# Attention scores from float32r high and low parts in two row tiles, with the rows laid out by selection matmuls

### What is the reference?

```python
x = x + _layernorm(_L0_attn_ref(_layernorm(x), w_qkv, b_qkv, w_out, b_out))     # x: (4, 1024, 256) float32
x = x + _layernorm(_L0_ffn_ref(_layernorm(x), topk_idx, topk_weight, gate, up, down))  # 256 tokens, 16 experts
x = x + _layernorm(_L1_attn_ref(_layernorm(x), w_qkv, b_qkv, w_proj, b_proj))
x = x + _layernorm(_L1_ffn_ref(_layernorm(x), weight, bias))                     # binarized weight

# layer 0 attention, 16 heads of 16 dimensions
scores = jnp.einsum('bhqd,bhkd->bhqk', q, k) / math.sqrt(Hd)
scores = scores + causal[None, None]
attn = jax.nn.softmax(scores, axis=-1)
out = jnp.einsum('bhqk,bhkd->bhqd', attn, v)
# layer 1 attention
scores = jnp.einsum('bqhd,bkhd->bhqk', q, k) / hd
bias = slopes[:, None, None] * (pos[None, :] - pos[:, None])[None]
scores = jnp.where(causal[None, None], scores + bias[None], jnp.finfo(scores.dtype).min)
attn = jax.nn.softmax(scores, axis=-1)
```

### Which lines change?

Each product is rounded to float32r by ScalarE (the high part), and VectorE writes the rest, also as float32r (the low part). Matmuls with 0/1 selection matrices place the parts of a head in 48 rows: three blocks of 16, high x high, high x low and low x high. Two heads share the 128 partitions, one in rows 0 to 63 and one in rows 64 to 127, and their score matmuls are row tiles that write to two neighbouring banks. ScalarE and VectorE copy the laid-out rows from PSUM to SBUF and add the rows of ones. Masks are added by bfloat16 matmuls, two per head and diagonal block, in place of the vector instruction with a mask, and the maximum of both banks is one plain reduction. The maxima have two parts, and SyncE issues their two transfers. Maximum scores, probability scores and transposed maxima take turns in one ring of three bank pairs. The scale of the scores is moved into the exponential. The experts' products use two banks in place of three; the selections for the first half of layer 1 stand between experts 16 to 19, and layer 1 makes no scores before its projections are complete.

```diff
-Q_BLOCKS = [0, 1, 2, 0, 1, 0]
-K_BLOCKS = [0, 0, 0, 1, 1, 2]
-Q_RUNS = [(0, 0, 3), (3, 0, 2), (5, 0, 1)]
-K_RUNS = [(0, 0, 3), (3, 1, 2), (5, 2, 1)]
-QK_ROWS = 6 * HD
-MAX_ROW = QK_ROWS
-POS_ROWS = 12
-POS_ROW = MAX_ROW + PARTS
+ROWS = P // 2
+PAIRS = GH // 2
+MAX_ROW, MAX_PARTS = 3 * HD, 2
+TOP_ROWS = MAX_PARTS * GH * CT
+POS_ROW, POS_ROWS = MAX_ROW + MAX_PARTS, 12
+Q_HIGH, Q_LOW, K_HIGH, K_LOW = range(4)
+SELECTED = {Q_HIGH: (0, 1), Q_LOW: (2,), K_HIGH: (0, 2), K_LOW: (1,)}
+SCALE = (0.25, 0.0625)
...
-DEPTH = 3
+SLOTS = 3
+LEAD = 0.4
...
+def pairs_together(columns):
+    return PAIRS if 2 * columns <= C else 1
...
+    def take(s):
+        slot = min(range(SLOTS), key=lambda each: free[each])
+        slot_of[s], before[s], users[slot] = slot, users[slot], s
+        return slot
...
+            masked, _, per, _, _, keys = maximum_units(layer, qc)[s[2]]
+            slot = take(s)
+            pe = at + per * (keys + 2 * masked * masked_keys(layer)) / 2.2e3 + 0.03
+            dve = max(dve, pe + 0.1) + 2 * per * keys / 0.96e3 + 0.065
+            free[slot] = dve + 0.1
...
-            q_dram=[nc.dram_tensor(f"q_parts{layer}", [NG, query_columns(layer) // C, PARTS, HD, GH, C], BF16).ap()
-                    for layer in range(2)],
-            k_dram=nc.dram_tensor("k_parts", [NG, S // C, PARTS, HD, GH, C], BF16).ap(),
...
+            later_keys=[sb(f"later_keys{layer}", [P, 2, masked_keys(layer)], BF16) for layer in range(2)],
+            earlier_queries=sb("earlier_queries", [P, 2, P], BF16),
+            select=sb("select", [P, PAIRS, 4, 2, 4, HD]),
+            place_positions=sb("place_positions", [P, 2, P], BF16),
...
+            kT=sb("kT", [P, NG, PAIRS, S]),
+            scratch=sb("scratch", [P, SCRATCH]),
+            prob=sb("prob", [P, PROBS, PAIRS, 2, C]),
+            tops=sb("tops", [P, most, 2, 2, PAIRS, CT]),
+            rest=sb("rest", [P, most, 2, PAIRS * CT]),
+            topp=sb("topp", [P, most, TOP_ROWS]),
+            topT=sb("topT", [TOP_ROWS, 2, P]),
...
-    def straight(sp, i):
-        u, m = order[i]
-        chunk, here = columns(u, m)
-        if m % 2 == 0:
-            sp.wait_ge(low_done, i + 1)
-            dst = (kT if m >= 2 else qT)[:, 0, chunk, :, here]
-            for block, part in enumerate(K_BLOCKS if m >= 2 else Q_BLOCKS):
-                sp.dma_start(dst[block * HD:(block + 1) * HD], parts[0:64, i, part, 0:width(m)])\
-                    .then_inc(arrived[0][u][0], 16)
-    def store(engine, i):
-        u, m = order[i]
-        chunk, here = columns(u, m)
-        engine.wait_ge(low_done, i + 1)
-        for g in groups(i):
-            half = g % 2
-            dst = (k_dram if m >= 2 else q_dram)[g, chunk, :, :, :, here]
-            engine.dma_start(dst.rearrange("a r j t -> (r j) a t"), parts[64 * half:64 * half + 64, i, :, 0:width(m)])\
-                .then_inc(stored[keys_sem(i)][g], 16)
-    def groups(i):
-        return (2, 3) if order[i][1] % 2 else (1,)
-    def beside(sp, i):
-        straight(sp, i)
-        store(sp, i)
-        if i == 2:
-            load_both(sp, 0)
-    def load_both(sp, i):
-        for earlier in (i, i + 1):
-            for g in groups(earlier):
-                load(sp, earlier, g)
-    def load(engine, i, g):
-        u, m = order[i]
-        chunk, here = columns(u, m)
-        keys = m >= 2
-        before = i // HALF if layer == 0 else (0 if keys else 2) if i >= HALF else 1
-        engine.wait_ge(stored[keys_sem(i)][g], 16 * (before + 1))
-        for first, part, count in (K_RUNS if keys else Q_RUNS):
-            to = slice(first * HD, (first + count) * HD)
-            if keys:
-                ins = engine.dma_start(kT[to, g, u].rearrange("r j t -> r (j t)"),
-                                       k_dram[g, u, part:part + 1].rearrange("a r j t -> a r (j t)")
-                                       .to_broadcast([count, HD, GH * C]))
-            else:
-                ins = engine.dma_start(qT[to, g, chunk, :, here],
-                                       q_dram[g, chunk, part:part + count, :, :, here].rearrange("a r j t -> (a r) j t"))
-            ins.then_inc(arrived[g][u][keys_sem(i)], 16)
+            return slice(u * C, (u + 1) * C)
+        return slice(u * q_columns, (u + 1) * q_columns) if layer else slice(0, C)
...
-            split(dve, BESIDE)
             normalise(dve, 3, range(2))
-            for i in range(BESIDE + 1, HALF):
-                split(dve, i)
-            take_values(dve, 0)
-            t["early_maxima1"](dve, 0, slice(0, DEPTH))
...
-            split(dve, i)
-            if layer and i == HALF + 1:
-                t["early_maxima1"](dve, 0, slice(DEPTH, EARLY_UNITS))
-            if i in VALUES_AT[layer]:
-                take_values(dve, VALUES_AT[layer][i])
-            if layer and i == HALF + 1:
-                t["early_maxima1"](dve, 1, slice(None))
-                t["early_maxima1"](dve, 0, slice(EARLY_UNITS, None))
-    def split(dve, i):
-        w = width(order[i][1])
-        left = qk32[:, i % 4, 0:w]
-        dve.wait_ge(qk_left, 2 * i + 2)
-        dve.wait_ge(t["vector_linked"],
-                    linked(t, nc.vector.tensor_tensor(left, left, parts[:, i, 0, 0:w], ALU.subtract)))
-        dve.wait_ge(t["vector_linked"], linked(t, nc.vector.tensor_copy(parts[:, i, 1, 0:w], left)))
-        nc.vector.tensor_tensor(parts[:, i, 2, 0:w], left, parts[:, i, 1, 0:w], ALU.subtract).then_inc(low_done, 1)
+            lower(dve, i)
+            if i % HALF:
+                leave_second(dve, i - 1)
+            if i % HALF == HALF - 1:
+                take_values(dve, i // HALF)
+                leave_second(dve, i)
+    def lower(dve, i):
+        u, m = order[i]
+        here = slice(0, width(m))
+        if i == 0:
+            dve.wait_ge(t["early_loaded"], 16 * len(early))
+        dve.wait_ge(rounded, i + 1)
+        nc.vector.scalar_tensor_tensor(parts[:, i % 3, 1, here].bitcast(F32R), psum[:, product_bank(i), here],
+                                       t["b_qk"][:, layer, m:m + 1], parts[:, i % 3, 0, here], ALU.add, ALU.subtract)\
+            .then_inc(low_done, 1)
+    def rows_of(i, a):
+        u, m = order[i]
+        groups = slice(2 * (m % 2), 2 * (m % 2) + 2)
+        if m >= 2:
+            return kT[:, groups, a, columns(u, m)].bitcast(F32R)
+        return qT[:, groups, 0 if layer else u, a, columns(u, m)].bitcast(F32R)
+    def leave_second(dve, i):
+        m = order[i][1]
+        source = psum[:, select_bank(i, 1):select_bank(i, 1) + 2, 0:width(m)]
+        dve.wait_ge(selected, 2 * i + 2)
+        if m >= 2:
+            dve.wait_ge(t["select_made"], 1)
+            ins = nc.vector.tensor_scalar(rows_of(i, 1), source, t["ones_column"][:], None, ALU.add)
+        else:
+            ins = nc.vector.tensor_copy(rows_of(i, 1), source)
+        ins.then_inc(second_left, 1)
+    def leave_first(act, i):
+        m = order[i][1]
+        source = psum[:, select_bank(i, 0):select_bank(i, 0) + 2, 0:width(m)]
+        act.wait_ge(selected, 2 * i + 1)
+        if m >= 2:
+            act.wait_ge(t["select_made"], 1)
+            ins = nc.scalar.activation(rows_of(i, 0), source, ACT.Identity, bias=t["ones_column"][:])
+        else:
+            ins = nc.scalar.copy(rows_of(i, 0), source)
+        ins.then_inc(first_left, 1)
...
+    def make_select(pool):
+        ident, both = t["ident"][:], norm[:, 1, 3, 0:ROWS]
+        pool.wait_ge(early_loaded, 16 * len(early))
+        def link(ins):
+            links[0] += 1
+            ins.then_inc(constants_set, 1)
+            pool.wait_ge(constants_set, links[0])
+        links = [2]
+        link(nc.gpsimd.tensor_tensor(both, ident[:, 0:ROWS], ident[:, ROWS:P], ALU.add))
+        for kind, blocks in SELECTED.items():
+            for b in blocks:
+                link(nc.gpsimd.tensor_copy(t["select"][:, :, kind, :, b, :].bitcast(F32R),
+                                           both.rearrange("p (d a h) -> p a h d", a=PAIRS, h=2)))
+        link(nc.gpsimd.tensor_tensor(t["ones_column"][:], both[:, MAX_ROW:MAX_ROW + 1], both[:, MAX_ROW + 1:MAX_ROW + 2], ALU.add))
+        t["ones_column_made"] = links[0]
+        nc.gpsimd.tensor_copy(t["ones_column"][:], t["ones_column"][:]).then_inc(select_made, 1)
...
-    def leave(act, i):
+    def round_high(act, i):
         m = order[i][1]
+        here = slice(0, width(m))
+        if i == 0:
+            act.wait_ge(t["early_loaded"], 16 * len(early))
         act.wait_ge(qk_made, i + 1)
-        if i >= 4:
-            act.wait_ge(low_done, i - 3)
-        for dst in (qk32[:, i % 4, 0:width(m)], parts[:, i, 0, 0:width(m)]):
-            nc.scalar.activation(dst, psum[:, qk_at[i], 0:width(m)], ACT.Identity, bias=t["b_qk"][:, layer, m:m + 1],
-                                 scale=scale if m < 2 else 1.0).then_inc(qk_left, 1)
+        if i >= 3:
+            act.wait_ge(selected, 2 * (i - 2))
```

(186 more changed lines are left out.)

379 lines of the change are left out of this document (166 added, 213 removed).

### Where does the old version spend its time?

The page is one execution under the profiler, slowest core; times in us unless marked ns, Lnnn a source line. Parts: engine busy times, 40 slices in busy tenths (PEclk is TensorE's granted clock), DMA queues, the critical chain, the costliest instruction groups (busy, mean ns, idle before and its releaser), DMA issues.

```text
span 443.4 us, 5977 instructions; the slowest of 8 cores (415.5 to 443.4 us)
## 1 busy us (share of the span) xinstructions
PE 357.5 (81%) x2073; PEld 182.6 (41%) x2073; DVE 270.5 (61%) x821; ACT 164.4 (37%) x328; POOL 103.6 (23%) x177
## 2 busy tenths in 40 slices
PE   0696798388799999899996999988666699899652
PEld 0454143133223342334665777766212244345341
DVE  2578988376969999105331573358688589911552
ACT  1243055145165757576110112222103365576211
POOL 1424025474043102321218120010203000000163
PEclk9999579678769999899996999999855899899958
DMA  7146969740000150100781330204534600000001
GB/s 199 35 97 173 192 178 156 192 60 16 7 19 1 32 151 16 50 13 1 198 240 55 106 108 8 71 2 107 137 94 97 124 3 1 1 3 2 0 1 47
DMA packets 29786, 33.20 MB, mean 75 GB/s; under 512 B 9755, under 2 KB 22747, under 8 KB 29740
## 3 DMA queue, kind: packets, MB, share of 16 engines
q1 hardware_dynamic: 21719, 25.18, 22.0%
q0 software_dynamic: 7424, 7.49, 7.9%
q10 hardware_dynamic: 612, 0.15, 0.2%
HBM read 23.53 MB, written 4.78 MB: 64 GB/s over the span
## 4 chain that ended last, share of the span: by engine, by line
PE 56%; DVE 20%; DMA 11%; issue 5%; POOL 3%; ACT 3%; SPq 0%; POOLq 0%; DVEq 0%
PE psum L982 11%; PE psum L968 10%; PE psum L949 8%; DVE psum L1042 7%; PE psum L1410 7%; PE psum L823 5%; DMA qT<-topT 5%; PE psum L1428 4%; PE psum L1215 3%; DVE tops L1046 3%; ACT prob L1013 2%; DMA kT<-k_parts 2%; PE psum L971 2%; DMA x<-in_x 2%; POOL rstd L423 2%
## 5 line engine op out<-in xcount | busy, mean ns | idle before, releaser
L1013 ACT ACTIVATE prob<-psum 128x512 f32<-128x512 f32 (+3 forms) x240 | 119.5, 560 | 118.5 <-PE psum L971 92.2
L949 PE MATMUL psum<-kT,qT 96*128 96x512 bf16 (+5 forms) x288 | 92.6, 390 | 20.3 <-DVE tops L1042 10.8
L1042 DVE CUSTOM_DVE_ANT_0 psum<-psum,mask_row 128x256 f32<-128x256 f32 (+3 forms) x192 | 92.9, 541 | 25.0 <-PE psum L949 24.3
L968 PE MATMUL psum<-qT,kT 99*128 99x512 bf16 (+11 forms) x320 | 89.7, 342 | 13.3 <-DMA qT<-topT 11.1
L1046 DVE TENSOR_REDUCE tops<-psum 128x1 f32<-128x512 f32 x96 | 61.5, 683 | 12.8 <-PE psum L949 12.3
L982 PE MATMUL psum<-prob,val 128*32 128x512 f32 (+7 forms) x640 | 67.1, 497 | 0.0
L949 PEld LDWEIGHTS psum<-kT,qT 96*128 96x128 bf16 (+1 forms) x288 | 26.1, 105 | 81.9 <-DVE tops L1042 38.5
L968 PEld LDWEIGHTS psum<-qT,kT 99*128 99x128 bf16 (+1 forms) x320 | 32.4, 103 | 53.8 <-ACT prob L1013 25.7
L971 PE MATMUL psum<-unseen,ident_b 128*128 128x128 bf16 (+1 forms) x256 | 47.1, 217 | 0.0
L422 POOL TENSOR_SCALAR shifted<-moments 128x1 f32<-128x1 f32 (+2 forms) x23 | 5.5, 240 | 145.4 <-DVE moments L409 144.9
L1085 POOL DMA_DIRECT2D norm<-qk x32 | 15.8, 500 | 74.5 <-ACT qk L1023 74.5
(11 more groups left out here) (107 smaller groups left out, 389.3 us busy)
## 6 DMA issues: line engine op xcount, KB each, us to landing
prob<-in_w_in SPq DMA_DIRECT2D x14, 256.0 KB, 2.9
prob<-in_w_down SPq DMA_DIRECT2D x14, 128.0 KB, 3.4
k_parts<-scratch POOLq DMA_DIRECT2D x9, 192.0 KB, 7.0
kT<-k_parts POOLq DMA_DIRECT2D x9, 192.0 KB, 4.1
w_qkv<-in_w_qkv SPq DMA_DIRECT2D x2, 768.0 KB, 9.8
kT<-scratch SPq DMA_DIRECT2D x24, 64.0 KB, 2.9
w_qkv<-in_w_in SPq DMA_DIRECT2D x6, 256.0 KB, 5.1
q_parts<-scratch SPq DMA_DIRECT2D x6, 192.0 KB, 7.3
```

What stands on the lines that cost most here:

```text
L949: last = nc.tensor.matmul(bank[:, i * keys:(i + 1) * keys], qT[0:rows, g, qc, h, j * P:(j + 1) * P], kT[0:rows, g, k0 // C, h, k0 % C:k0 % ...
L968: last = nc.tensor.matmul(to, kT[0:rows_max, g, kb // CT, h, kb % CT * P:(kb % CT + 1) * P], qT[0:rows_max, g, qc, h, q0 - qc * C:q1 - qc ...
L1013: nc.scalar.activation(prob[:, v % PROBS, h0:h0 + count, 0:q1 - q0], scores[:, e % DEPTH, 0:count * (q1 - q0)].rearrange("p (h q) -> p h q ...
L1042: last = nc.vector.tensor_tensor_reduce(cols, cols, t["mask_row"][:, layer, C - keys:C], 1.0, 2 * MASKED, ALU.add, ALU.max, accum_out=tops ...
```

### How fast was the old version?

| | us |
|---|---|
| Median of 2 runs | 440.26 (440.02 to 440.5) |
| The profiled execution's own time | 445.16 |
| Its span on the slowest core (core 2) | 443.4 |
| Spans of the 8 cores | 415.5 to 443.4 |
| TensorE busy, core 2 | 357.5 (81%) |
| VectorE busy | 270.5 (61%) |
| ScalarE busy | 164.4 (37%) |
| GpSimd busy | 103.6 (23%) |

### What did the forecast say?

Before, the row layout by DMA was taken as the first bound, then TensorE and VectorE together; after, VectorE bounds layer 0. Sum: 440 - 45 (layer 0) - 17 (layer 1) + 3 (selections) = 381 us, range 362 to 415.

### Faster or slower?

Slower: a run takes 5.9% more time than it did.

The changed kernel takes 468.78 us (median of 11 runs, 466.49 to 470.18), 1.059 times the time before (95% interval 1.054 to 1.064). The kernel before, measured beside it, took 443.55 us (median of 10 runs), so the change is 25 us slower, where 59 us faster was forecast. The ratio leaves out executions in which one die took longer at a lower granted clock.

The account below looks back on a forecast made before the run.

Parts of the forecast that it names:

- The layout by DMA would leave the path: Layer 0's early stretch, 60 to 100 us: removing the DRAM round trip frees scores that waited for the row layout.
- the start: Start of layer 0: selection matmuls and PSUM copies make its scores begin later, near 52 us, but with every row there.
- The maxima of the first half of the queries: Layer 0: 20,500 columns at 512 in 683 ns take 27 us and end near 80 instead of 105 us.
- VectorE would bound layer 0's attention: Rest of layer 0: VectorE bounds it, 71 us and some waits, say 83; layer 0 ends near 163 us, 45 earlier.
- Two heads side by side would halve the score matmuls' time on TensorE: Rest of layer 0's attention, before 105 to 208 us: score matmuls lose half their TensorE time if heads run side by side.
- Layer 1 would gain 17 us: Layer 1: full rate starts about 20 us after the experts' end instead of 57; 41,000 columns of maxima come behind it.
- Two to four microseconds for selections between the experts: Stage of the experts: it stays as it is, with 2 to 4 us more for added selections.
- The rival that would have made it slower: TensorE's score matmuls: several float32r passes a column, or row tiles in turn, double 39.7 us; near 475 us, slower 0.11.

### Why was the prediction wrong?

**The main cause.** The forecast was 381 us, 362 to 415, and the kernel took 468.78, 25 us more than before. In layer 0's attention the way from one engine to the next had been covered by other work before and stood bare after: VectorE's reductions of a group of four heads, the parts of its maxima, their transposition on TensorE, a copy, a DMA into the rows, the first exponential. In the changed kernel 8.3 us pass from the last reduction of a group to its first exponential (168.98 to 177.28 us), 1.0 us of exponentials is left to do meanwhile, and ScalarE idles for 6.7 us at the end. In the kernel before, the same way took 10.8 us, with 6.0 us of exponentials in it and 1.2 us of idle time at its end. With the transfer and the wait for it taken out of the changed kernel, it took 447.0 us; with the reductions halved, 445.7 us; in both layer 0's attention fell from 169.6 to 147 us. So the attentions gained nothing (layer 0's went from 164.0 to 169.6 us), and two additions, expected to be small beside their gain, stayed: layer 0's scores begin 6.9 us later, and the stage of the experts takes 13.7 us longer, since matmuls were added where TensorE has no idle time.

**The layout by DMA would leave the path.** Right, and the start as well: the first reduction came at 52.1 us against 52 forecast, and the DMA share fell from 0.71 to 0.04. The wait behind it was read as the bound of the early stretch, though; behind it stood the next one. The maxima of the first half of the queries, put at 27 us by the rate of the reductions, were to end near 80 us. In the trace VectorE copies the last of them, transposed, at 96 us, 43 us after the first reduction; before it was at 91, and not at 105 as the forecast read it, so there was less to win. Measured from the first reduction the early stretch did gain, 7 us up to the fifth group's maxima (72.8 us before, 65.5 after); the rest of the stage lost 13 (91.2 and 104.1).

**VectorE would bound layer 0's attention.** This step failed: 73,700 columns at the rate of the reduction and "some waits" were put at 111 us, and it took 169.6. The sum divided the work by the rate of the busiest engine. VectorE was busy for 102 of 171 us, ScalarE for 79, and neither rate bounds. With VectorE's reductions halved the stage still fell (38 us less work, 23 us less time), and with ScalarE's exponentials halved, 30 us less work, it didn't (169.5 us): the reductions are on the path by the order of the work, not by the engine's load. The forecast had 12 us for all waits of three shared bank pairs and no term for the transfer of the maxima, which alone made TensorE wait 12.9 us. Before, the exponentials of one group went on while the maxima of the next travelled: ScalarE had exponentials to take at 159.5 and again at 162.8 us, behind the reduction that ended at 157.6. In the changed kernel the two streams are in step, the probability scores have caught up, and nothing is left to fill the transfer. Why exactly they catch up was not tried: fewer, larger units in flight (three bank pairs for both, where there were six banks) is a candidate that no run isolated, and no run put the overlap back.

**Two heads side by side would halve the score matmuls' time on TensorE.** The mechanism was right, the size was not. Two heads do run side by side, and a float32r column costs hardly more than a bfloat16 one (230 ns for 512 columns with repeated weights, against 219). These lines of the changed kernel's timeline, at full clock, show it:

```profile
53.01 0.36 PE L959 MATMUL psum<-kT,qT 64*128 64x256 f32 x1
...
53.04 0.36 PE L959 MATMUL psum<-kT,qT 64*128 64x256 f32 x1
53.20 0.14 PEld L964 LDWEIGHTS psum<-later_keys,eyes 64*128 64x128 bf16 x4
53.21 0.28 PE L964 MATMUL psum<-later_keys,eyes 64*128 64x128 bf16 x3
```

The second head starts 30 ns after the first here, and 3 ns in most pairs. But the next matmul comes 200 ns after the pair's start, where 256 bfloat16 columns took 109 in the kernel before. Over the trace a pair of 512 columns takes 320 to 340 ns from start to start, against twice 219 ns for bfloat16: a quarter less, not half; of 256 columns 200 to 220 against twice 109; of 128 columns 140 to 160 against twice 55, which is more. With every pair repeated the repetition, whose weights are the same, costs 230 ns. So about 100 ns a pair come with new weights, and float32r weights load in 182 to 187 ns (both heads of a pair at once), bfloat16 ones in 95 to 98. By these spacings layer 0's scores cost 52 in place of 63 us of TensorE, and the new mask groups take back some of that.

```profile
L959 PEld LDWEIGHTS psum<-kT,qT x288: 182/187/335, 52.5 to 418.2; 64*128 64x128 f32 x144
```

```profile
L949 PEld LDWEIGHTS psum<-kT,qT x288: 95/98/152, 41.3 to 382.5; 96*128 96x128 bf16 x96, 111*128 111x128 bf16 x48
```

The first is of the changed kernel, the second of the one before (shortest, median, longest ns). It was not this that decided: with all score pairs streamed twice the stage took only 10.6 us more for 31 us of added columns. With the mask matmuls of the maxima left out it took 170.8 us; that run says less, since the clock fell too, to 0.75.

**Not foreseen: the clock.** In layer 0's attention the granted clock fell from 0.85 to 0.81, and the loss is in the second half: up to the fifth group's maxima it rose from 0.77 to 0.87, behind them it fell from 0.94 to 0.80 (medians of the cores). From 119 to 200 us it was 0.76, often at the 1.2 GHz level. Windows of the kernel before (two) and of the changed one (two) in that half (busy us of PE, PEld, DVE, ACT and POOL, granted clock, DMA share, GB/s):

```profile
105.00:150.00 45.00, 41.34 (x256) 14.84 (x255) 38.96 (x113) 23.06 (x49) 10.21 (x17) 0.85 0.04 9
150.00:209.00 59.00, 55.77 (x380) 20.77 (x382) 31.95 (x98) 40.05 (x79) 13.08 (x23) 0.97 0.18 49
```

```profile
107.00:150.00 43.00, 35.11 (x270) 14.82 (x266) 27.70 (x36) 17.23 (x24) 10.20 (x17) 0.70 0.04 9
150.00:200.00 50.00, 42.58 (x368) 18.27 (x368) 30.27 (x33) 27.48 (x30) 8.28 (x13) 0.81 0.22 55
```

TensorE was nearly full there before, 97 of 104 us at 0.85 and 0.97; after the change it was busy for 78 of 93 us at 0.70 and 0.81. What the pairs saved there went into idle time and a slower clock. The clock followed how full TensorE was: 0.75 with the mask matmuls out, 0.94 with the scores doubled, 0.88 with the reductions halved, 0.89 with the wait for the maxima gone. The Trainium skill, "TensorE: Matmul & The Clock Gate", section "HAM oscillation — how this bites in real kernels", tells of a kernel whose TensorE falls back to the slower clock again and again because it waits for DMAs; by that rule, the traces agree, as the clock rose from 0.81 to 0.89 without the wait for the transfer. Of the 22.5 us that the missing transfer gave, 12.8 were TensorE's busy time, shorter by the better clock, and 9.8 its idle time. Whether the changed kernel would have won at the clock of the one before, no run shows.

**Layer 1 would gain 17 us.** It gained nothing: from the last expert product to the last probability matmul 122.0 us against 118.8. The stretch before the first probability matmul did hold a DMA chain, but the kernel before also reduced maxima in it: its first reduction came 10.4 us after the last expert product, and 45 of the stage's 96 were started before the first probability matmul. The changed kernel projects first and reduces afterwards. Its first reduction came 29.2 us after the last expert product, where the full rate was forecast from 20 us on. From there to the last probability matmul it took 93.5 us, while 41,000 columns at the forecast's rate of reduction are 55: the same step as in layer 0, a stage sized by VectorE's rate.

**Two to four microseconds for selections between the experts.** This term was too small, and it left out what came along. The stage took 13.7 us longer. TensorE is busy for 33.4 of 34 us there, so each added matmul counts in full. Groups of the changed kernel from 284 to 316 us:

```profile
L825 PE MATMUL psum<-parts,select 64*128 64x256 f32 (+1 forms) x32 | 5.0, 383 | 0.2 <-ACT kT L633 0.2
L808 PE MATMUL psum<-normT,w_qkv 128*128 128x512 f32 (+1 forms) x12 | 4.8, 521 | 0.0
...
L853 PE MATMUL psum<-w_qkv,normT 128*128 128x256 f32 x16 | 3.7, 386 | 0.0
...
L836 PE MATMUL psum<-pos_k,place_positions 24*128 24x512 bf16 x8 | 1.6, 385 | 0.0
...
L836 PE MATMUL psum<-pos_q,place_positions 24*128 24x256 bf16 x8 | 1.1, 278 | 0.0
```

These are 16.2 us. Only 7.7 of them are selections (5.0) and the placing of positions (2.7). The other 8.5 are products of layer 1's first half: query and key products (L808, 4.8) and values (L853, 3.7). Of products the kernel before had 2.6 us there (two, 0.86 and 1.72 us in its chain) and did the rest later, in time that it spent waiting for DMAs. No run took any of them out, so this rests on the traces alone.

**The rival that would have made it slower.** The forecast's way to a slower time, float32r in several passes a column or the two row tiles one after the other, with 475 us, did not happen. The kernel got slower without it, and that 468.78 is near 475 is chance.

### What carries over to other kernels?

Before dividing a stage's work by the rate of its busiest engine, follow one item through all engines, and ask what each has to do while the longest transfer on that path runs; if the change brings two streams into step, the overlap that hid the transfer is gone. Work that moves from the DMA queues to a full engine is paid in full (here 7.7 us of selections and positions among the experts, by the traces), even where the DMA looked like the bound. To find what paces a stage whose engines all have idle time, shorten one engine's part at a time: here 30 us off ScalarE changed nothing and 38 us off VectorE gave 23. Look at the granted clock each time, since part of such a gain can be the clock's.

### What did the runs show of the hardware?

Two 64-row float32r matmuls of 512 columns side by side cost 230 ns where the same weights came again and 320 to 340 ns where each pair had new ones, and for pairs of 128 columns two bfloat16 matmuls one after the other (110 ns) were cheaper than the pair (140 to 160 ns). The Trainium skill, "TensorE: Matmul & The Clock Gate", section "The mechanism", states that tiles of different rows overlap and that matmuls start and end in the order of the program; the traces agree with both (3 to 30 ns between the starts of a pair; TensorE idle for 2.10 us in front of a matmul that waited for the maxima, while VectorE ran dry for want of the scores behind it). And work added to a waiting TensorE can hide for the greater part: 31 us of added columns cost layer 0's attention 10.6 us, as they fell into waits and the granted clock rose from 0.81 to 0.94.
